# Constant rows stored at another place, one matrix composed transposed, six places for relative rows, value matmuls in bursts of four

## What was changed

The two transfers of constant rows go from the first phase's SyncE block to the first attention of batch entry 0. The second matrix is composed transposed, as 16 accumulated matmuls of 512 columns in place of 64 of 128, copied to a spare tile, turned back by four transposes and copied to W2. The copies of relative rows rotate through six places, two of them in a tile that is free in this phase, and the fetch of a tile is issued behind the store of the tile two later, not one later. The exponentials rotate through eight places (two in the same free tile), and the value matmuls of four key tiles stand together.

```diff
@@ -257,7 +257,7 @@
                     k_rows(i, knear[1], s_rest)
 
 
-def attend_quads(nc, tag, b, QT, KT, V, L, attn, con, s_near, s_rest):
+def attend_quads(nc, tag, b, QT, KT, V, L, attn, con, s_near, s_rest, fill=None):
 
     QUADS, J, GRP = H // 4, 4, 4
     NTILE = QT_N * J
@@ -279,6 +279,13 @@
             ph.sem(n) for n in "s z sub t exp pv vh os f rz div clear".split())
         with nc.Block() as block:
 
+            @block.sync
+            def _(sp):
+                if fill is not None:
+                    zp, zero_rows, one_rows, s_fill = fill
+                    sp.dma_start(zero_rows.rearrange("r (a c) -> r a c", c=C), spread(zp[0:MR - KR, 0:1, 0:C], [MR - KR, H * N // 2 // C, C])).then_inc(s_fill, 16)
+                    sp.dma_start(one_rows.rearrange("r (a c) -> r a c", c=P), spread(con["ones"][0:KM - KR, :].unsqueeze(1), [KM - KR, 2 * GKV * N // P, P])).then_inc(s_fill, 16)
+
             @block.tensor
             def _(pe):
                 def scores(hq, i, v):
@@ -564,14 +571,15 @@
                         key_rows(sp, KT[:, 0], kd[0], j, i, slice(0, nv // GKV), nv).then_inc(s_near, 16)
 
 
-def attend_direct(nc, tag, QT, KT, V, attn, con, EBT, scratch, qd, kd, parts, s_one, s_near, s_rest, s_last, s_parts):
+def attend_direct(nc, tag, QT, KT, V, attn, con, spare, EBT, scratch, qd, kd, parts, s_one, s_near, s_rest, s_last, s_parts):
 
     PB, J, GRP = (H // 4) * QT_N, 4, 4
     GROUPS = B * PB
     NQ, NK = SPLIT * H // J, SPLIT * SPLIT
     TILES = GROUPS * J
     W, BW = DH + 1, 3 * P
-    ZR, AR, PR, RR = 3, 8, 6, 3
+    ZR, AR, PR, RR = 3, 8, 8, 3
+    RW = 4 + (TOK - 2 * J * P) // REL
     AHEAD = 3 * J + 2
     idf, idb, fold = con["idf"], con["idb"], con["fold4"]
     lo = lambda qt: max(qt - 1, 0) * P
@@ -594,7 +602,8 @@
         return found
 
     with phase(nc, tag) as ph:
-        rows = ph.sb("rows", [P, 4, REL])
+        near = ph.sb("rows", [P, 4, REL])
+        rows = [near[:, i, :] for i in range(4)] + [spare[:, 2 * J * P + i * REL:2 * J * P + (i + 1) * REL] for i in range(RW - 4)]
         A = ph.sb("A", [P, AR, BW])
         Zb = ph.sb("Zb", [P, ZR, J, BW])
         mm = ph.sb("mm", [P, AR, 2])
@@ -604,7 +613,8 @@
         mp = ph.sb("mp", [P, ZR, MR // J + SPLIT, J], BF16)
         own_col = ph.sb("own_col", [P, J], BF16)
         mr = ph.sb("mr", [P, 2, P], BF16)
-        Pt = ph.sb("Pt", [P, PR, J * P])
+        own_pt = ph.sb("Pt", [P, PR - 2, J * P])
+        Pt = [own_pt[:, i, :] for i in range(PR - 2)] + [spare[:, i * J * P:(i + 1) * J * P] for i in range(2)]
         Vh = ph.sb("Vh", [P, B, QT_N, GKV, 32])
         Os = ph.sb("Os", [P, GRP * P])
         rz = ph.sb("rz", [P, GRP, J])
@@ -613,7 +623,7 @@
         psO = ph.pb("psO", [P, GRP * P])
         (s_rel, s_rows, s_s, s_h, s_m, s_sub, s_mp, s_mt, s_me, s_u, s_exp, s_pv, s_os, s_f, s_rz, s_div, s_clear, s_vh, s_small) = (
             ph.sem(n) for n in "rel rows s h m sub mp mt me u exp pv os f rz div clear vh small".split())
-        s_wr = [ph.sem(f"wr{i}") for i in range(4)]
+        s_wr = [ph.sem(f"wr{i}") for i in range(RW)]
         s_bias = [ph.sem(f"bias{i}") for i in range(AR)]
         s_mq = ph.sem("mq")
         s_load = ph.sem("load")
@@ -704,7 +714,7 @@
                     pe.wait_ge(s_exp, q + 1)
                     for j in range(J):
                         last = nc.tensor.matmul(psO[32 * j:32 * j + 32, (qt % GRP) * P:(qt % GRP + 1) * P], Vh[:, b, order(qt)[i], hq, :],
-                                                Pt[:, q % PR, j * P:(j + 1) * P], start=i == 0, stop=i == QT_N - 1)
+                                                Pt[q % PR][:, j * P:(j + 1) * P], start=i == 0, stop=i == QT_N - 1)
                     last.then_inc(s_pv, 1)
 
                 def turn_max(G, out):
@@ -739,13 +749,13 @@
                             if G + 1 < GROUPS:
                                 turn_max(G + 1, out)
                         if i == 1 and G >= 1:
-                            values(G - 1, 6)
-                            values(G - 1, 7)
-                        if i > 1 and i % 2 and G >= 0:
-                            values(G, i - 3)
-                            values(G, i - 2)
-                values(GROUPS - 1, 6)
-                values(GROUPS - 1, 7)
+                            for k in range(4, 8):
+                                values(G - 1, k)
+                        if i == 5 and G >= 0:
+                            for k in range(4):
+                                values(G, k)
+                for k in range(4, 8):
+                    values(GROUPS - 1, k)
                 to_rows(GROUPS // GRP - 1, take(extra_item(GROUPS), ("extra", GROUPS)))
 
             @block.vector
@@ -855,9 +865,9 @@
                 def gather(u):
 
                     act.wait_ge(s_rel, u + 1)
-                    if u >= 4:
-                        act.wait_ge(s_wr[u % 4], 16 * (u // 4))
-                    nc.scalar.activation(rows[:, u % 4, :], psT[:, rel_at(u) % RR, 0:REL], ACT.Copy).then_inc(s_rows, 1)
+                    if u >= RW:
+                        act.wait_ge(s_wr[u % RW], 16 * (u // RW))
+                    nc.scalar.activation(rows[u % RW], psT[:, rel_at(u) % RR, 0:REL], ACT.Copy).then_inc(s_rows, 1)
 
                 for G in range(-4, GROUPS):
                     for i in range(QT_N):
@@ -867,7 +877,7 @@
                             act.wait_ge(s_u, q + 1)
                             if q >= PR:
                                 act.wait_ge(s_pv, q - PR + 1)
-                            nc.scalar.activation(Pt[:, q % PR, :], psT[:, unit_item(G, i) % RR, :], ACT.Exp).then_inc(s_exp, 1)
+                            nc.scalar.activation(Pt[q % PR], psT[:, unit_item(G, i) % RR, :], ACT.Exp).then_inc(s_exp, 1)
                         if i % 2 and 0 <= G * J + i // 2 + AHEAD < TILES:
                             gather(G * J + i // 2 + AHEAD)
 
@@ -878,12 +888,12 @@
                     sp.wait_ge(s_rows, u + 1)
                     if u >= QT_N:
                         sp.wait_ge(s_bias[u % AR], 16 * (u // AR))
-                    sp.dma_start(scratch[u % QT_N][:, 0:REL], rows[:, u % 4, :]).then_inc(s_wr[u % 4], 16)
+                    sp.dma_start(scratch[u % QT_N][:, 0:REL], rows[u % RW]).then_inc(s_wr[u % RW], 16)
 
                 def fetch(u):
                     qt = (u // J) % QT_N
 
-                    sp.wait_ge(s_wr[u % 4], 16 * (u // 4 + 1))
+                    sp.wait_ge(s_wr[u % RW], 16 * (u // RW + 1))
                     if u >= AR:
                         sp.wait_ge(s_h, u - AR + 1)
                     src = scratch[u % QT_N]
@@ -923,8 +933,8 @@
                             key_rows(sp, KT[:, 1], kd[1], n // SPLIT, n % SPLIT, slice(0, 2 * GKV), 2 * GKV).then_inc(s_load, 16)
                         if 0 <= u < TILES:
                             store(u)
-                        if 0 <= u - 1 < TILES:
-                            fetch(u - 1)
+                        if 0 <= u - 2 < TILES:
+                            fetch(u - 2)
                 for i in range(AR):
                     sp.wait_ge(s_bias[i], 16 * (TILES // AR))
 
@@ -967,7 +977,7 @@
         psN = psG[:, 0, 0:P]
         psC, psR = psG[:, 1, 0:P], psG[:, 1, P:3 * P].rearrange("p (a k) -> p a k", a=2)
         psK = psG[:, 0, P:3 * P].rearrange("p (a k) -> p a k", a=2)
-        ps1, ps2 = psO[:, 0:512], psO[:, 512:1024].rearrange("p (f c) -> p f c", c=C)
+        ps1, ps2 = psO[:, 0:512], psO[:, 512:1024]
         (s_own, s_exp, s_arg, s_wide, s_col, s_ok, s_n, s_thr, s_cmp, s_pre, s_kept, s_place) = (
             ph.sem(n) for n in "own exp arg wide col ok n thr cmp pre kept place".split())
         s_l, s_larg, s_lexp, s_sc, s_mm, s_w12 = (ph.sem(n) for n in "l larg lexp sc mm w12".split())
@@ -1140,7 +1150,9 @@
                 dve.wait_ge(s_mm, 1)
                 v.tensor_copy(W1[:], ps1).then_inc(s_w12, 1)
                 dve.wait_ge(s_mm, 2)
-                v.tensor_copy(W2[:], ps2).then_inc(s_w12, 1)
+                v.tensor_copy(junk[:, 0:DFF], ps2).then_inc(s_w12, 1)
+                dve.wait_ge(s_mm, 3)
+                v.tensor_copy(W2[:], ps1.rearrange("p (f c) -> p f c", c=C)).then_inc(s_w12, 1)
 
                 def scale(e):
 
@@ -1221,9 +1233,12 @@
                 last.then_inc(s_mm, 1)
                 pe.wait_ge(s_sc, 2)
                 pe.wait_ge(s_a2, 16)
+                for k in range(KT_C):
+                    last = nc.tensor.matmul(ps2, B2[:, k, :], A2[:, k, :], start=k == 0, stop=k == KT_C - 1)
+                last.then_inc(s_mm, 1)
+                pe.wait_ge(s_w12, 2)
                 for f in range(FT):
-                    for k in range(KT_C):
-                        last = nc.tensor.matmul(ps2[:, f, :], A2[:, k, f * P:(f + 1) * P], B2[:, k, :], start=k == 0, stop=k == KT_C - 1)
+                    last = nc.tensor.transpose(ps1[:, f * C:(f + 1) * C], junk[:, f * P:(f + 1) * P], idf[:])
                 last.then_inc(s_mm, 1)
 
```

(8 more changed lines are left out.)

## What the kernel has to compute

```python
x = x + ln(attn0(ln(x)))      # 16 heads, score + pi * (pre @ pre.T), softmax, @ v
x = x + ln(experts(ln(x)))    # 8 experts, top 2, capacity 640
x = x + ln(attn1(ln(x)))      # 4 key/value groups, score + relative bias
x = x + ln(ffn1(ln(x)))       # gelu(x @ W1) @ W2

# attn1
dist = clip(pos[None, :] - pos[:, None], -127, 127) + 127
scores = q @ k.T + einsum("bhqd,kqd->bhqk", q, E[dist])
out = softmax(scores) @ v

# W1 (128 x 512) and W2 (512 x 128), each from 32 primitives of rank 64
W = einsum("k,kir,kro->io", softmax(vals), A[idx], B[idx])
```

## Baseline

| what | value |
|---|---|
| time, median of 3 runs | 1597.62 us (1597.53 to 1607.02) |
| profiled execution: own time; span of its records | 1600.26 us; 1598.5 us |
| TensorE matmul busy over the span | 1346.5 us (84%) |
| VectorE, ScalarE, GpSimd busy | 898.6, 808.8, 729.4 us (56%, 51%, 46%) |
| experts: TensorE's idle time before `x_psA` L1235, by the DMA of `x_xe` | 16.7 us |
| experts: matmuls of L1220 (W1) and of L1226 (W2), busy | 16.4 us and 14.5 us |
| second attention, 1200 to 1240 us: granted clock, matmuls | 0.83, 392 |
| second attention, 1280 to 1320 us: granted clock, matmuls | 1.00, 482 |

### One profiled run, no edit

The page is one execution under the profiler, slowest core; times in us unless marked ns, Lnnn a source line. Parts: engine busy times, 40 slices in busy tenths (PEclk is TensorE's granted clock), DMA queues, the critical chain, the costliest instruction groups (busy, mean ns, idle before and its releaser), DMA issues. The chain is left out here.

```text
span 1598.5 us, 37820 instructions
## 1 busy us (share of the span) xinstructions
PE 1346.5 (84%) x14415; PEld 898.5 (56%) x14415; DVE 898.6 (56%) x2426; ACT 808.8 (51%) x1571; POOL 729.4 (46%) x1348
## 2 busy tenths in 40 slices
PE   0899999989999998417699446999999999999957
PEld 0477777746777777315476312555555565555535
DVE  2456666636666664672223164666665767777652
ACT  0455555545555554200222063666765777777653
POOL 1166666615666664006155413545454555555500
PEclk9999999999999999558899765999998999999988
DMA  6520000035000000351145356777777676677500
GB/s 176 111 49 2 2 2 2 2 73 86 2 2 2 2 2 2 108 195 45 59 82 108 46 120 194 212 193 197 200 181 182 182 199 188 184 195 190 149 1 27
DMA packets 114925, 158.04 MB, mean 99 GB/s; under 512 B 15464, under 2 KB 100328, under 8 KB 113328
## 3 DMA queue, kind: packets, MB, share of 16 engines
q1 hardware_dynamic: 107960, 150.74, 35.8%
q0 software_dynamic: 6784, 4.87, 2.3%
HBM read 87.73 MB, written 67.83 MB: 97 GB/s over the span
## 5 line engine op out<-in xcount | busy, mean ns | idle before, releaser
L437 ACT ACTIVATE t_Pt<-t_psT 128x512 f32<-128x512 f32 x512 | 278.8, 595 | 231.1 <-PE t_psT L331 231.1
L379 DVE CUSTOM_DVE_ANT_0 t_Z<-t_psS,a0b_L 128x1024 f32<-128x1024 f32 x256 | 310.1, 1220 | 147.2 <-issue 144.0
L870 ACT ACTIVATE t_Pt<-t_psT 128x512 f32<-128x512 f32 x512 | 286.3, 596 | 127.2 <-PE t_psT L677 68.1
L331 PE MATMUL t_psT<-idf,t_Z 128*128 128x128 f32 x2048 | 278.1, 279 | 11.1 <-POOL t_Z L402 8.1
L402 POOL TENSOR_SCALAR t_Z<-t_Z,t_m 128x1024 f32<-128x1024 f32 x256 | 287.2, 1122 | 0.0
L331 PEld LDWEIGHTS t_psT<-idf,t_Z 128*128 128x128 f32 x2048 | 222.4, 143 | 100.4 <-issue 54.3
L764 DVE TENSOR_REDUCE t_mm<-t_psS 128x1 f32<-128x640 f32 (+1 forms) x256 | 219.3, 857 | 87.3 <-PE t_psS L663 54.0
L663 PE MATMUL t_psS<-a1b_KT,a1b_QT 72*128 72x512 bf16 (+3 forms) x672 | 210.8, 343 | 0.8 <-DVE t_mm L765 0.8
L706 PE MATMUL t_psO<-t_Pt,t_Vh 128*32 128x128 f32 x4096 | 168.4, 283 | 0.5 <-ACT t_Pt L870 0.5
L290 PE MATMUL t_psS<-a0b_KT,a0b_QT 72*128 72x512 bf16 x512 | 153.9, 382 | 5.1 <-PEq L78 3.3
L860 ACT ACTIVATE t_rows<-t_psT 128x384 f32<-128x384 f32 x256 | 125.8, 492 | 52.5 <-DMA relative_rows<-t_rows 42.6
(11 more groups left out here) (333 smaller groups left out, 1533.1 us busy)
## 6 DMA issues: line engine op xcount, KB each, us to landing
relative_rows<-t_rows SPq DMA_DIRECT2D x256, 192.0 KB, 3.6
t_A<-relative_rows SPq DMA_DIRECT2D x192, 192.0 KB, 3.6
t_A<-relative_rows SPq DMA_DIRECT2D x64, 128.0 KB, 2.9
a1b_QT<-query_parts SPq DMA_DIRECT2D x24, 192.0 KB
x_B<-in_b SPq DMA_DIRECT2D x1, 4096.0 KB
x_A<-in_a SPq DMA_DIRECT2D x1, 4096.0 KB
a0b_QT<-query_parts SPq DMA_DIRECT2D x6, 576.0 KB
a0b_KT<-key_parts SPq DMA_DIRECT2D x18, 192.0 KB
```

The source lines that it names most:

```text
L331: last = nc.tensor.transpose(psT[:, half, k * P:(k + 1) * P], Z[:, j, kt * P:(kt + 1) * P], idf[:])
L379: nc.vector.tensor_tensor_reduce(out=Z[:, j, :], in0=psS[:, j % 2, :], in1=L[:, qt, :], scale=1.0, scalar=3e38, op0=ALU.add, op1=ALU.min, ...
L437: nc.scalar.activation(Pt[:, qt % 2, j, half * (N // 2):(half + 1) * (N // 2)], psT[:, half, :], ACT.Exp).then_inc(s_exp, 1)
L870: nc.scalar.activation(Pt[:, q % PR, :], psT[:, unit_item(G, i) % RR, :], ACT.Exp).then_inc(s_exp, 1)
```

## A guess before measuring

The prediction took the second attention as TensorE-bound only in its later part, with relative-row copies waiting for stores in the earlier part. It summed 1597.6 - 13 - 10 - 7 = 1567.6 us and predicted 1567 us, between 1549 and 1586.

## Measured

The edit saved 2.8% of the run time.

The changed kernel took 1555.8 us (median, 1551.4 to 1556.98), the kernel before 1598.39 us: a ratio of 0.9718 (95% interval 0.969 to 0.9745), 42.6 us by the medians. The profiled execution took 1556.94 us; its records span 1555.2 us.

What follows compares the result with a forecast made beforehand.

Steps and rivals of the forecast that it cites:

- The constant rows: Kernel start: moving the two transfers into the first attention takes out 14.1 us and gives back about 1 us; 13 us gained.
- The relative rows: Second attention, 1040 to 1200 us: two more places and the later fetch save about 9%, 14 us, counted as 10 us.
- The bursts: Value matmuls: 128 bursts fewer at a fixed 0.22 us make 29 us; a quarter counted for overlap, 7 us.
- The second matrix: Transposed second matrix: counted as zero, since TensorE afterwards waits for expert rows anyway.
- The risk: Longer bursts starve ScalarE's exponentials, TensorE pauses, its clock drops; six stretches losing about 8 us each undo everything: 1615 us.

## Looking back

### Why the prediction was right in direction and short in size

The prediction was 1567 us (1549 to 1586); the kernel took 1555.8 us. The gain was 42.6 us where 30 were forecast, and its main cause is the later fetch of relative rows: alone it took the kernel to 0.9823 of its time, some 28 us. The forecast went by four terms. In what follows, entry 0 and entry 1 are the two batch entries, which the second attention works on one after the other.

**The constant rows, forecast 13 us.** The mechanism and the size held. The layer norm had waited for SyncE to issue the two transfers (10.24 + 3.88 us); it started at 14.74 us for 28.43, 13.7 us sooner, and with this move alone the kernel took 12.2 us less (interval 7.4 to 17.1 us). The 1 us that the forecast gave back to running transfers can't be told from the variation of the first attention: it took 263 us in one kernel with the transfers in it, and 269 us in one without.

**The relative rows, forecast 10 us; this is the step that was mis-sized: it measured 28 to 32 us, and is the main cause of the gain.** The forecast saw that TensorE was slower in the earlier part of the second attention (441 matmuls in 40 us against 486) and that the path of the relative rows was the reason. Then three things went wrong.

First, it started from the wrong wait. It read that ScalarE's copy waits 42.6 us for a place whose store has not landed, and counted on two more places and the later fetch together, without telling which of them was needed; that the needed one was in the change was partly luck. Six places alone gave nothing (ratio 0.9999, 0.9973 to 1.0026). The later fetch alone, with four places, gave 0.9823, some 28 us; put back into the changed kernel, the early fetch cost 31.7 us of the second attention. SyncE's program is one sequence: before, it issued a store, then waited until the store before that one had landed, to fetch it, and no further store could leave meanwhile. From 1040 to 1200 us it stood there 76.5 of 160 us, and ScalarE waited 27.0 us for places and VectorE 19.0 us for fetched rows. One more store between a store and its fetch brings SyncE's wait to 0.6 us in the changed kernel (2.4 us with this edit alone); the waits of ScalarE and VectorE are gone from this stretch, and TensorE's matmuls in 40 us go from 441 to 490. Why this order cost time in entry 0 alone stays open: in entry 1 SyncE stood there 86.2 of 160 us, and TensorE lost nothing. Letting ScalarE issue the 45 loads and stores that entry 0 has beside this changed nothing (ratio 1.0007).

Second, it then cut 14 us to 10 because "each store still takes its time". Here a store's time cost nothing once SyncE no longer stood still for it: with the later fetch alone a store still took 2.8 us to land in that stretch (3.6 us before), and yet the whole lag went, not a share of it.

Third, it took 160 us as the slow stretch, but all of entry 0 was slow: its four times eight groups took 75.1 + 72.2 + 70.0 + 72.8 = 290.1 us, against 4 x 64.8 = 259.2 us at the pace of entry 1. The difference of 30.9 us was there to be read in the trace of before, and the later fetch alone gained 30.5 us of the second attention. A part of it fell in a stretch with a lower granted clock (0.83 from 1200 to 1240 us) and was not separated. But the clock alone did not make entry 0 slow: from 1040 to 1200 us it was granted 1.00, and each 40 us had 436 to 460 matmuls, against 476 to 489 from 1240 to 1480 us.

**The bursts, forecast 7 us.** The forecast took a fixed 0.22 us for each of the 128 bursts left out, 29 us in the sum, and counted a quarter of it. The mean per matmul fell from 41 to 150.3 / 4096 = 36.7 ns, 18 us in the sum and not 29. The time of the loop fell from 64.8 to 64.4 us per eight groups, 0.4 x 8 = 3.2 us in all; the second attention of the changed kernel is 2.4 us shorter than with the later fetch alone. Alone, the bursts changed nothing that the times show (0.9998, interval 0.9971 to 1.0025), and entry 0 stayed slow with them, at 70.4 to 76.2 us per eight groups. Sums of busy time are no durations here, because the matmuls of neighbouring groups overlap: 18 us less of it shortened the loop by some 3 us. The Trainium skill, "Trainium Kernel Development and Optimization", section Performance Expectations, says that matmul busy time is a bad metric for how close a kernel is to roofline, because matmuls are pipelined. The Trainium skill, "TensorEngine Tiling (Array Packing)", section Key Properties, says that a change of tiling mode drains TensorE. In this kernel 128 bursts fewer gave some 3.2 us, so by estimate a burst left out was worth 25 ns; whether a drain is what it saves no run here shows.

**The second matrix, forecast zero.** By the trace it held, though this part was not run alone: TensorE finished 1.4 us closer to the arrival of the expert rows and waited for them still, 10.68 us for 12.04.

**The risk** that longer bursts would starve the exponentials and let the clock drop did not come true. The stretch from 1200 to 1240 us, granted 0.83 before, has nothing like it in the changed kernel, where the stretches of 40 us from 980 to 1460 us are all granted 1.00, the full 2.4 GHz.

The parts add up about: 0.9823 x 0.9924 is 0.9748 for fetch and constant rows, and the rest to 0.9718 is 4.8 us, of which the pace of the loop shows some 3 us for the bursts. The three intervals are each 4 to 6 us wide to either side, so this rest is not clear of the noise.

### What to carry to other kernels

A queue that stores a tile and fetches it back should put enough other orders between the two that the store has landed when the fetch comes to its turn; look at the storing engine's own waits, not only at the engine that lacks a place. Such a wait is a loss only where an engine stands still for what is issued late: here 76.5 of 160 us cost time in one batch entry, and 86.2 of 160 us cost none in the other. Where a loop has a slow and a fast part with the same work, the difference of their paces over the whole slow part is an estimate of the gain to be had (here 30.9 us, and 30.5 us were gained). Orders that take long to issue go where the issuing engine has nothing else to do and no barrier waits for it.

### What the runs showed of the hardware that was not expected

- With the later fetch, the stores landed sooner, though the loop moved more in a second. On the page of the kernel before a store of relative rows took 3.6 us from issue to landing in the median (first line); with the later fetch alone it took 2.2 us (second line):

```profile
relative_rows<-t_rows SPq DMA_DIRECT2D x256, 192.0 KB, 3.6
...
relative_rows<-t_rows SPq DMA_DIRECT2D x256, 192.0 KB, 2.2
```

  From 1040 to 1200 us alone it was 3.6 and 2.8 us, while the traffic from 1080 to 1120 us rose from 197 to 216 GB/s. All kernels with the early fetch had 3.1 to 3.7 us, the two with the later one 2.2 to 2.5 us. Why they land sooner was not tried.
- Issuing the two transfers of constant rows took SyncE 10.24 and 3.88 us at the start of the program, and 0.92 and 38.76 us in the first attention. What held the second one there was not tried.
- It made no difference whether SyncE or ScalarE issued the 45 loads and stores of queries and keys that entry 0 of the second attention has (ratio 1.0007, 0.9973 to 1.0041; from 1080 to 1120 us 197 and 198 GB/s). The Trainium skill, "DMA: Bandwidth & Descriptors", section Rules for kernel authors, says that spreading transfers over engines does not help bandwidth and saves issue time alone. This run agrees for the bandwidth; it saved SyncE's issue time, and the kernel gained nothing.
- The first attention of entry 0 varied by 6 us from kernel to kernel (263.1 to 269.1 us), with a pause of TensorE early in it that was between 1.9 and 4.7 us in seven of the eight traces, whether or not the constant rows were issued there. What sets these pauses stays open.
